# Row flags and path of an alignment stage moved to GpSimd and TensorE, its scan edge read from PSUM, blocks moved SBUF to SBUF

## The edit

GpSimd multiplies the flags into the diagonal, masks theta, and makes the path's marks in four operations for each group of eight slots. TensorE sums theta from three flags with weights and ScalarE evicts it. DVE keeps the two comparisons, now one slot at a time, and the last group. The edge matmul writes two copies, of which the scan reads one in PSUM as its initial value and ScalarE copies the other for the next steps. The distances are computed in a part of 128 and a part of 384 columns. Blocks 0 to 7 of the distances, and blocks 0 to 3 of the path, move by one DMA per block and batch within SBUF; the rest still goes through DRAM. The two program blocks of the stage become one. Setup, constants and removed code are cut from this diff.

```diff
+        HALVES = (slice(0, P), slice(P, S))
...
-        R = sb("R", [32, SLOTS + 1, W + 1])
+        R = sb("R", [33, SLOTS + 1, W + 1])
...
+        CHUNKS = [(lo, lo + 8) for lo in range(0, 96, 8)] + [(96, LAST), (LAST, SLOTS)]
...
+        TH = [(max(lo - LAG, 0), hi - LAG) for lo, hi in CHUNKS[:-1]] + [(LAST - LAG, SLOTS)]
...
+        PATHS = [(99, SLOTS)] + [(lo, lo + 8) for lo in range(91, 2, -8)] + [(0, 3)]
+        psE, psD, psG, psT = g.ps[0:3], g.ps[3:5], g.ps[5], g.ps[6:8]
+
+        def edge_psum(t, copy):
+            return psE[t % 3][32 * copy:32 * copy + 32, t:t + 1]
...
+        def block_rows(t, k, b):
+            p = b * BLK + BLK - 1 - k
+            return t[p:p + 1, LAG * k:LAG * k + T]
...
+            @block.gpsimd
+            def _(pool):
+                def diagonal(c):
+                    lo, hi = CHUNKS[c]
+                    pool.wait_ge(s.isn, c + 1)
+                    nc.gpsimd.tensor_tensor(dg[:, lo:hi, 0:W], isq[:, lo:hi], isn[:, lo:hi], ALU.mult
+                                            ).then_inc(s.dg, 1)
+
+                def real_rows(c):
+                    lo, hi = max(TH[c][0], T), TH[c][1]
+                    pool.wait_ge(s.th, c + 1)
+                    nc.gpsimd.tensor_tensor(th[:, lo:hi], th[:, lo:hi], row_ok(lo, hi), ALU.mult).then_inc(s.ok, 1)
+
+                def on_path(n):
+                    lo, hi = PATHS[n]
+                    pool.wait_ge(s.R, 2 * SLOTS - lo)
+                    pool.wait_ge(s.Redge, 2 * (SLOTS - LAG) - lo)
+                    nc.gpsimd.tensor_tensor(z[:, lo:hi], I[:, lo + 1:hi + 1, 1:], I[:, lo:hi, 1:], ALU.subtract
+                                            ).then_inc(s.zy, 1)
+                    nc.gpsimd.tensor_tensor(y[:, lo:hi], I[:, lo + 1:hi + 1, 0:W], I[:, lo:hi, 1:], ALU.subtract
+                                            ).then_inc(s.zy, 1)
+                    pool.wait_ge(s.zy, 2 * n + 1)
+                    nc.gpsimd.tensor_tensor(z[:, lo:hi], dg[:, lo:hi, 1:], z[:, lo:hi], ALU.mult).then_inc(s.m, 1)
+                    pool.wait_ge(s.zy, 2 * n + 2)
+                    pool.wait_ge(s.m, n + 1)
+                    nc.gpsimd.tensor_tensor(path[:, lo:hi], y[:, lo:hi], z[:, lo:hi], ALU.subtract).then_inc(s.P, 1)
+
+                nc.gpsimd.memset(zero[:], 0.0)
+                nc.gpsimd.memset(D[:], 0.0).then_inc(s.zero, 1)
+                for c in range(NCH - 1):
+                    diagonal(c)
+                    if c and TH[c - 1][1] > T:
+                        real_rows(c - 1)
+                real_rows(NCH - 2)
+                for n in range(len(PATHS) - 1):
+                    on_path(n)
...
+                def theta(c):
+                    lo, hi = TH[c]
+                    act.wait_ge(s.ths, c + 1)
+                    nc.scalar.activation(th[:, lo:hi], theta_psum(c), ACT.Identity, bias=two[:]).then_inc(s.th, 1)
+
...
+                for n, c in enumerate(HALVES):
+                    act.wait_ge(s.d2, (n + 1) * B)
+                    nc.scalar.activation(dist[:, :, c], d2[:, :, c], ACT.Sqrt).then_inc(s.nsq, 1)
+                act.wait_ge(s.nsq, 4)
+                for b in range(B):
+                    act.dma_start(scr_d[b][PAD:PAD + T, :], dist[:, b, NEAR * W:]).then_inc(s.stored, 16)
+                act.wait_ge(s.zero, 1)
+                for k in (4, 5):
+                    for b in range(B):
+                        act.dma_start(block_rows(D, k, b), dist[:, b, k * W:(k + 1) * W]).then_inc(s.D3, 16)
+                act.wait_ge(s.init, 1)
                 for t in range(SLOTS - LAG):
-                    if t >= CH and t % CH == 2:
-                        diag_edge(t // CH - 1)
+                    for c in range(NCH - 2):
+                        if t == CHUNKS[c][1] + 5:
+                            diag_edge(c)
+                        if t == CHUNKS[c][1] + 8:
+                            theta(c)
...
+                    nc.scalar.activation(R[0:32, t + LAG + 1, 0:1], edge_psum(t, 1), ACT.Identity
+                                         ).then_inc(s.Redge, 1)
...
+                for k, t in enumerate(range(SLOTS - 1, LAG - 1, -1)):
+                    act.wait_ge(s.edge, SLOTS - LAG + k + 1)
+                    nc.scalar.activation(I[:, t - LAG, W:W + 1], edge_psum(t, 1), ACT.Identity
+                                         ).then_inc(s.Redge, 1)
...
+                def theta_sum(c):
+                    lo, hi = TH[c]
...
                     if c >= 2:
+                        pe.wait_ge(s.th, c - 1)
+                    nc.tensor.matmul(theta_psum(c), by_right[:], dg[:, lo:hi, 1:], start=True, stop=False)
+                    nc.tensor.matmul(theta_psum(c), by_left[:], isn[:, lo:hi], start=False, stop=False)
+                    nc.tensor.matmul(theta_psum(c), by_diag[:], dg[:, lo:hi, 0:W], start=False, stop=True
+                                     ).then_inc(s.ths, 1)
...
                 for t in range(SLOTS - LAG):
+                    for c in range(NCH - 2):
+                        if t == CHUNKS[c][1] + 4:
+                            diag_shift(c)
+                        if t == CHUNKS[c][1] + 7:
+                            theta_sum(c)
                     pe.wait_ge(s.R, t + 1)
+                    nc.tensor.matmul(psE[t % 3][0:64, t:t + 1], g.C("shift_r")[0:33], R[:, t + 1, W:W + 1],
                                      start=True, stop=True).then_inc(s.edge, 1)
...
+                for k, t in enumerate(range(SLOTS - 1, LAG - 1, -1)):
+                    pe.wait_ge(s.R, SLOTS + k + 1)
+                    nc.tensor.matmul(psE[t % 3][0:64, t:t + 1], shl[:], I[:, t, 0:1], start=True, stop=True
+                                     ).then_inc(s.edge, 1)
+                for c, ps, landed, n in ((slice(FAR * W, S), psD, s.pn0, B), (slice(0, FAR * W), psE, s.pn1, FAR * B)):
+                    pe.wait_ge(landed, 16 * n)
+                    for b in range(B):
+                        nc.tensor.matmul(ps[b][:, c], g.ctx[:, b], pn[:, b, c], start=True, stop=True).then_inc(s.dd, 1)
...
+                def diag_le_up(t):
+                    nc.vector.tensor_tensor(isq[:, t], R[0:32, t, 0:W], R[0:32, t, 1:], ALU.is_le)
+
+                def not_left(t):
+                    i = nc.vector.tensor_tensor(isn[:, t], q[:, t], R[0:32, t + 1, 0:W], ALU.is_le)
+                    if t + 1 in [hi for lo, hi in CHUNKS]:
+                        i.then_inc(s.isn, 1)
...
+                def last_chunk():
+                    lo, hi = CHUNKS[-1]
+                    dve.wait_ge(s.isn, NCH)
+                    dve.wait_ge(s.dg, NCH - 1)
                     nc.vector.tensor_tensor(dg[:, lo:hi, 0:W], isq[:, lo:hi], isn[:, lo:hi], ALU.mult
                                             ).then_inc(s.dg, 1)
...
+                    lo = TH[-1][0]
+                    dve.wait_ge(s.dg, NCH)
+                    nc.vector.scalar_tensor_tensor(out=X[:, lo:hi], in0=isn[:, lo:hi], scalar=1.0,
                                                    in1=dg[:, lo:hi, 0:W], op0=ALU.subtract, op1=ALU.subtract
...
+                                                   ).then_inc(s.last, 1)
+                    dve.wait_ge(s.last, 1)
+                    nc.vector.tensor_tensor(X[:, lo:hi], X[:, lo:hi], row_ok(lo, hi), ALU.mult).then_inc(s.last, 1)
+                    dve.wait_ge(s.last, 2)
+                    dve.wait_ge(s.dge, NCH)
+                    nc.vector.scalar_tensor_tensor(out=th[:, lo:hi], in0=dg[:, lo:hi, 1:], scalar=2.0,
+                                                   in1=X[:, lo:hi], op0=ALU.subtract, op1=ALU.mult
+                                                   ).then_inc(s.last, 1)
+                    dve.wait_ge(s.last, 3)
...
+                for to, weight in ((by_right, -0.75), (by_left, -1.25), (by_diag, 1.25)):
+                    nc.vector.tensor_scalar(to[:], g.C("ident")[0:32, 0:32], weight, None, ALU.mult)
+                nc.vector.memset(two[:], 2.0)
...
+                nc.vector.memset(R[32:33, :, W:], BIG)
...
+                landed = {0: (s.D0, 2), 2: (s.D1, 2), 4: (s.D2, 4), 8: (s.D3, 4), 12: (s.D4, 4), 16: (s.D5, 2)}
                 for t in range(SLOTS):
...
+                    if t in landed:
+                        dve.wait_ge(landed[t][0], 16 * landed[t][1])
+                    if t > LAG:
+                        dve.wait_ge(s.Redge, t - LAG)
+                    if t:
                         dve.wait_ge(s.R, t)
+                    nc.vector.tensor_tensor(q[:, t], R[0:32, t, 0:W], R[0:32, t, 1:], ALU.min).then_inc(s.q, 1)
+                    diag_le_up(t)
+                    if t >= LAG:
+                        dve.wait_ge(s.edge, t - LAG + 1)
                     dve.wait_ge(s.q, t + 1)
+                    first = (g.C("init0")[0:32] if t == 0 else R[0:32, t + 1, 0:1] if t < LAG else
+                             edge_psum(t - LAG, 0))
```

(193 more changed lines are left out.)

142 lines of the change are left out of this document (19 added, 123 removed).

## What the kernel has to compute

```python
def _align_one(small, large):                 # small 77 x 128, large 512 x 128
    D = sqrt(max(aa + bb - 2.0 * small @ large.T, 0.0))
    R[i, j] = D[i, j] + min(R[i-1, j], R[i, j-1], R[i-1, j-1])   # R of the border is 1e30
    # backtrack from (76, 511) to (0, 0): the smallest of diagonal, up, left at each step
    i_idx, j_idx, valid = _backtrack(R, 77, 512)
    expanded = zeros((512, 128)).at[j_idx].add(small[i_idx] * valid)
x = x + expanded
```

## Baseline

| | us |
|---|---|
| median of three runs | 836.47 |
| own time of the profiled execution | one of 833.18, 838.24 and 836.47; not listed which |
| span of its profile | 830.3 |
| DVE busy, share of the span | 620.8, 75% |
| ACT busy, share of the span | 460.1, 55% |
| POOL busy, share of the span | 81.3, 10% |
| first operation of the stage (ACT square) starts | 306.05 |
| first forward step starts | 319.55 |
| the forward loop's last scan ends | 385.17 |
| first backward step starts | 388.60 |
| the backward loop's last scan ends | 452.48 |
| last addition of the stage (DVE, into x) ends | 463.39 |

### One profiled run, no edit

The page is one execution under the profiler, slowest core; times in us unless marked ns, Lnnn a source line. Parts: engine busy times, 40 slices in busy tenths (PEclk is TensorE's granted clock), DMA queues, the critical chain, the costliest instruction groups (busy, mean ns, idle before and its releaser), DMA issues. The chain is left out here.

```text
span 830.3 us, 9974 instructions
## 1 busy us (share of the span) xinstructions
PE 629.1 (76%) x2711; PEld 381.9 (46%) x2711; DVE 620.8 (75%) x1660; ACT 460.1 (55%) x1084; POOL 81.3 (10%) x68
## 2 busy tenths in 40 slices
PE   4798899899889863443332735899999999999666
PEld 2365555556555522332111311556666666666332
DVE  1687788778778436999997186598889888888257
ACT  3578777787877543443222210556655565565365
POOL 0000000000000000000000000133333333332000
PEclk9799999999999875555555566999999999999899
DMA  5001101001010003000000000000000000001000
GB/s 205 0 2 38 39 0 38 4 34 38 0 39 1 0 12 38 1 1 1 2 11 11 16 1 0 0 1 1 0 0 0 0 0 0 0 2 45 2 2 25
DMA packets 12553, 12.64 MB, mean 15 GB/s; under 512 B 7475, under 2 KB 10701, under 8 KB 12393
## 3 DMA queue, kind: packets, MB, share of 16 engines
q1 hardware_dynamic: 12329, 11.70, 5.0%
q10 hardware_dynamic: 192, 0.58, 0.2%
HBM read 10.23 MB, written 1.98 MB: 15 GB/s over the span
## 5 line engine op out<-in xcount | busy, mean ns | idle before, releaser
L1095 ACT ACTIVATE at_prob<-banks,at_bias 128x512 f32<-128x512 f32 x128 | 86.8, 683 | 92.9 <-DVE at_bias L1180 92.9
L1052 PEld LDWEIGHTS banks<-at_pT,at_vd 128*32 128x32 f32 x1024 | 109.2, 110 | 24.8 <-issue 23.5
L1037 PE MATMUL banks<-at_kc,at_QT 128*128 128x512 f32 x256 | 118.4, 605 | 1.5 <-DVE at_V L1203 1.5
L1052 PE MATMUL banks<-at_pT,at_vd 128*32 128x128 f32 x1024 | 117.8, 273 | 1.0 <-DVE at_pT L1184 1.0
L1139 POOL TENSOR_TENSOR at_kc<-at_kc,at_kl 128x512 f32<-128x512 f32 x32 | 40.5, 1267 | 632.5 <-DVE at_kc L1168 632.5
L1184 DVE STREAM_TRANSPOSE at_pT<-at_prob 128x1024 f32<-128x1024 f32 x64 | 79.3, 1240 | 14.0 <-ACT at_prob L1095 14.0
L1176 DVE TENSOR_REDUCE at_mx<-banks 128x2 f32<-128x1024 f32 x64 | 78.2, 1221 | 4.9 <-PE banks L1037 2.8
L1037 PEld LDWEIGHTS banks<-at_kc,at_QT 128*128 128x128 f32 x256 | 46.0, 189 | 53.7 <-issue 47.9
L334 PE MATMUL banks<-l_x,l_params 128*128 128x512 f32 x128 | 60.6, 618 | 2.8 <-DVE l_x L484 2.8
L341 PE MATMUL banks<-l_h,l_params 128*128 128x256 f32 x256 | 58.9, 383 | 0.0
L593 PE MATMUL banks<-dtw_R,consts 32*32 32x1 f32 x210 | 27.5, 198 | 36.6 <-DVE dtw_R L670 36.4
(11 more groups left out here) (240 smaller groups left out, 1167.4 us busy)
## 6 DMA issues: line engine op xcount, KB each, us to landing
l_params<-in_l SPq DMA_DIRECT2D x8, 774.5 KB, 4.4
params<-in_params SPq DMA_DIRECT2D x1, 1473.5 KB, 11.6
consts<-in_consts ACTq DMA_DIRECT2D x1, 550.0 KB, 4.7
x_rows<-in_x SPq DMA_DIRECT2D x1, 512.0 KB, 5.6
out<-out_rows SPq DMA_DIRECT2D x2, 256.0 KB, 2.5
scratch_heads<-at_oh SPq DMA_DIRECT2D x8, 56.0 KB
at_oT<-scratch_heads SPq DMA_DIRECT2D x1, 448.0 KB
dtw_D<-scratch_dist SPq DMA_DIRECT2D x2, 174.0 KB, 5.2
```

Of the source, the lines that this page charges most:

```text
L1037: nc.tensor.matmul(psS[p][:, c], QT[:, k % B, q0:q0 + P], kc[:, k % BODY], start=True, stop=True).then_inc(s.S, 1)
L1052: m = nc.tensor.matmul(psO[k % 2][0:G4 * DH, 0:P], vd[:, k % 2, r], pT[:, k % 2, :, r * Q32:(r + 1) * Q32], start=(r == 0), stop=(r == NR ...
L1095: nc.scalar.activation(prob[:, p, c], psS[p][:, c], ACT.Exp, bias=bias[:, p, c:c + 1], scale=float(SCALE), accum_out=sums[:, bass.ds(col, ...
```

## Measured

Slower: a run takes 4.2% more time than it did.

The changed kernel takes 869.25 us, the median of four runs (868.26 to 873.36), against 835.62 us for the kernel before in the same comparison. The ratio is 1.0425, with a 95% interval of 1.0382 to 1.0467: slower. The profiled execution took 870.07 us, with a span of 867.9 us. Outside the alignment stage the two spans agree within 1.0 us (830.3 - 157.3 = 673.0 and 867.9 - 193.9 = 674.0), so the loss lies in the stage.

| part of the stage, us | before | after | forecast |
|---|---|---|---|
| ahead of the first forward step | 13.5 | 8.5 | 9.0 |
| forward loop | 65.6 | 81.0 | 58.7 |
| between the loops | 3.4 | 2.3 | 2.5 |
| backward loop | 63.9 | 90.7 | 54.6 |
| behind the last scan | 10.9 | 11.4 | 10.0 |

What follows compares the result with a forecast made beforehand. The prediction took DVE's own serial operations to bound the alignment loops. It summed -8.9 + 2 - 9.3 - 4.5 - 0.9 - 0.9 = -22.5 us, so 814 us, 804 to 826 in 8 of 10 cases.

Steps and rivals of the forecast that it cites:

- The bare step: Alignment loops: a step without chunk work, priced at 0.53 us forward and 0.51 backward, 107 steps each: 56.7 and 54.6 us.
- GpSimd's price: Path operations: about 0.63 us per chunk of 256 columns, four taking 2.5 of the 4.1 us of eight backward steps.
- The forecast's way to the slow side: Backward loop: GpSimd operations take 1.6 us beside busy DVE, path lags, 30 us stand behind the last scan; 844 us.
- Chunk work off DVE: Both alignment loops: removing chunk work from DVE gains 8.9 us forward and 9.3 us backward.
- The forward loop's rest: Forward loop: 58.7 us, with theta's matmuls and the diagonal edge holding up the scan once in eight steps, 2 us in all.
- Ahead of the loops: Before the first forward step: first blocks go straight across after a quarter of the distances, taking 4.5 us off.
- Behind the last scan: After the backward loop: 10.9 us become about 10; twelve DMA issues eat most of what shorter matmuls give.

## Afterwards

### Why the prediction was wrong

The forecast was 814 us, 804 to 826, and the kernel took 869.25 us, against 835.62 for the kernel before: slower where faster was forecast. The main cause of the outcome is what the change did to DVE's own steps, in two ways, of about 31 and 21 us. The new waits stood in an order that delayed every operation that depended on DVE's last one: with the order alone turned, the alignment stage fell from 193.9 to 162.8 us and the kernel took 837.1. And GpSimd's path operations stopped DVE: with them left out the stage fell to 172.5 us and the kernel took 844.5. With both the stage fell to 144.2 us, against 157.3 in the kernel before, the kernel took 817.9, and the backward loop went from 90.7 to 55.7 us.

- **The bare step (107 x 0.53 forward, 107 x 0.51 backward).** This term of the sum failed first. A bare step is one without the work that is done once for a group of slots. The term took its length from the kernel before and counted only the operations that leave it. The step became 0.66 and 0.65 us: two of its operations wait for the one before them on DVE, and each started 0.07 us later. The change in the waits was in the diff and was never given a price. Turning the order gave steps of 0.53 and 0.51 us, just the numbers of the forecast. Reading the edge from PSUM was innocent: with the waits of the kernel before and the scan still reading PSUM the kernel took 837.7 us, and with the source back in SBUF and the waits kept it took 868.8.
- **GpSimd's price.** Its size was right (0.63 forecast for 256 columns, 0.66 measured), and four operations did fit into eight steps. The mistake was to treat it as work beside DVE, a cost that the sum put at nothing. A DVE operation with two inputs in SBUF that started beside it ended only when it ended: X took 0.67 us instead of 0.16. Without the path operations the backward loop was 20.1 us shorter. The forecast's way to the slow side had GpSimd slowed to 1.6 us for each operation and the path lagging behind; the path did not lag (GpSimd's last group was done 0.7 us ahead of the last scan's end), DVE did. The Trainium skill, SBUF — State Buffer, section "SBUF: two separate sides", says that the port pair shared by DVE and GpSimd is locked for a whole instruction, also by a DVE operation with two SBUF inputs against a GpSimd operation that reads SBUF; the trace agrees, with 0.66 us of GpSimd beside 0.67 of X.
- **Chunk work off DVE.** Right in its size: with both causes away the backward loop took 55.7 us against 63.9 before, where 54.6 was forecast.
- **The forward loop's rest.** With the order turned it still took 67.0 us, and 58.7 had been forecast. Eight steps take 4.60 us (350.22 to 354.82 between two of GpSimd's operations) and not 4.2, so what holds the scan up once in eight steps costs 4 to 5 us in all instead of the 2 forecast. That was sized for TensorE's sums of theta and the diagonal edge alone; in such a step the scan started 0.27 us late, behind the edge's matmul, and took 0.40 us instead of 0.28, ending with GpSimd's product of the flags. Most of the rest is in the first steps, which wait for the blocks: with both causes away the fourth q still waited 3.15 us for ScalarE, whose queue was issuing block DMAs until then. In the sum this stood at nothing.
- **Ahead of the loops.** Right: 13.5 became 8.5 us, and 9.0 had been forecast, 13.5 less 4.5 (the prediction wrote 13.8 for the 13.5, which doesn't enter its sum).
- **Behind the last scan.** 10.9 became 11.4 us, with 10.0 forecast. The term was sized by two issues of the path's load that took 0.70 us together; an issue of one block's rows, from one partition to 77 or back, took 0.76 to 0.79 us instead of 0.35.

### What to carry to other kernels

Before work moves to GpSimd, ask what DVE does meanwhile: if it runs operations with two SBUF inputs and GpSimd's read SBUF, they can stop each other. On this serial chain of 0.5 us steps 52 GpSimd operations, 33.0 us of busy time, cost the backward loop 20.1 us, where the work taken off DVE had been worth 8.2 (63.9 to 55.7). On such a chain price every semaphore wait that a change adds or moves, and try the wait that is met last in first place: that alone was worth 31 us of stage here. Take the price of a bare step from the old kernel only if its waits stay as they are.

### What the runs showed of the hardware

Two waits in front of one DVE operation cost 0.07 us or nothing, by their order alone: 0.65 against 0.51 us for a backward step with two such places.

What stops DVE beside GpSimd depends on both operations. From the timeline of the changed kernel ahead of the loops, while GpSimd fills D with zeros (it reads nothing):

```profile
304.08 3.04 POOL L594 MEMSET dtw_D<- 32x3424 f32 x1
...
304.42 0.29 DVE L741 SCALAR_TENSOR_TENSOR dtw_junk<-ctx 77x128 f32<-77x128 f32 x1
...
304.63 2.54 DVE L744 CAST dtw_shift_l<-consts 32x64 bf16<-32x64 f32 x1
...
304.74 2.45 DVE L746 TENSOR_SCALAR dtw_by_right<-consts 32x32 bf16<-32x32 f32 x1
```

The sum of squares with two f32 inputs ran through in the 0.29 us that it also took in the kernel before, where GpSimd was idle. But the small conversions to bf16 with one input, of 32 x 64 and 32 x 32 elements, took 2.54 to 2.33 us, until the fill ended; one of 32 x 32 had taken 0.16 us in the kernel before. Not every operation with one input stops so: beside the fill of the path, in the run with the order turned and the path operations left out (308.00 to 311.06), three conversions of 32 x 1 took 0.23 us together, and an operation on 77 x 128 elements from PSUM its usual 0.33. GpSimd's operations that read SBUF stopped DVE operations with two inputs of both types: X and the backward scan, in bf16, beside the path operations, and the flag with its two f32 inputs beside the product of the flags (0.65 us instead of 0.17).

The issue of a DMA that moves 77 rows of 128 bytes between 77 partitions and one held the queue twice as long as that of the path's load before (0.30 to 0.35 us). The two lines of the change, each with its count, the length of one issue (min/median/max ns) and the first and last start:

```profile
L825 SPq DMA_DIRECT2D dtw_D<-dtw_dist x8: 771/792/967, 308.9 to 314.9; - x8
```

```profile
L848 SPq DMA_DIRECT2D dtw_path_rows<-dtw_path x8: 759/760/827, 488.3 to 494.0; - x8
```
